# One load moved to a second DMA queue: source rows of the first batch on ScalarE's queue, the other loads reordered, the opening fillers regrouped

## The edit

ScalarE issues the two transfers of `src0` itself, right behind `x0` and ahead of its table load. SyncE skips `src0` and issues what is left in another order. The fillers, four groups before (12, 9, 3 and 8), are six groups (3, 4, 4, 8, 3 and 6), with two more events to wait for: the variance of the first target rows, and the raw statistics of the second. Nothing that is computed changes.

```diff
--- before.py
+++ after.py
@@ -38,7 +38,7 @@
 def program_steps():
 
     pe = [
-        ('keep', 12, 'x'), ('keep', 9, 'stats1'), ('keep', 3, 'rstd1'), ('xTa',), ('xTv',), ('keep', 8, ''), ('q1', 1), ('k1', 1), ('mT',), ('k1', 0),
+        ('keep', 3, 'x'), ('keep', 4, 'eps1'), ('keep', 4, 'rows0'), ('keep', 8, 'stats1'), ('keep', 3, 'rstd1'), ('xTa',), ('xTv',), ('keep', 6, ''), ('q1', 1), ('k1', 1), ('mT',), ('k1', 0),
         ('q1', 0), ('ff1', 3), ('max1', 0), ('v1', 1), ('ff1', 2), ('ff1', 1), ('ff1', 4), ('max1', 1), ('nm', 0, 0), ('v1', 0), ('ff1', 6),
         ('sT', 0, 1), ('sT', 0, 0), ('sc1', 0), ('sT', 1, 0), ('nm', 1, 0), ('v2', 0, 0), ('pv', 0, 0, 0), ('pv', 0, 0, 1), ('ff1', 0), ('k2', 0, 1),
         ('o3', 0), ('v2', 0, 2), ('k2', 0, 0), ('sc1', 1), ('xq', 0), ('ff2', 1, 1), ('q2', 0), ('pv', 1, 0, 1), ('pv', 1, 0, 0), ('sT', 1, 1),
@@ -69,9 +69,9 @@
         ('stats1', 1), ('stats1', 0), ('stats_s', 0), ('stats_s', 1), ('resid1',), ('stats2', 0), ('resid2',), ('stats2', 1), ('fin', 1), ('fin', 0),
     ]
     sp = [
-        ('load', 'x1'), ('load', 'x0'), ('load', 'wq1'), ('load', 'wk1'), ('load', 'src0'), ('load', 'wf1_1'), ('load', 'wf1_0'), ('load', 'wv1'),
-        ('load', 'src1'), ('load', 'wf1_2'), ('load', 'wk2'), ('load', 'wps'), ('load', 'wf2_3'), ('load', 'wf1_3'), ('load', 'wf2_1'),
-        ('load', 'wf2_0'), ('load', 'wv2'), ('load', 'rowb'), ('load', 'rowa'), ('load', 'wpe'), ('load', 'wf2_2'), ('load', 'wq2'), ('o3', 2),
+        ('load', 'x1'), ('load', 'x0'), ('load', 'src0'), ('load', 'wq1'), ('load', 'wk1'), ('load', 'wf1_1'), ('load', 'wv1'), ('load', 'wf1_0'),
+        ('load', 'src1'), ('load', 'wf1_2'), ('load', 'wf1_3'), ('load', 'wv2'), ('load', 'wk2'), ('load', 'wps'), ('load', 'rowa'), ('load', 'wf2_1'),
+        ('load', 'wq2'), ('load', 'rowb'), ('load', 'wf2_0'), ('load', 'wpe'), ('load', 'wf2_3'), ('load', 'wf2_2'), ('o3', 2),
         ('o3', 3),
     ]
     return pe, act, dve, pool, sp
@@ -348,6 +348,8 @@
             if pair_read(s, jp):
                 engine.held(i, *pair_read(s, jp))
 
+        by_row = [src[b:b + 1, :, :].rearrange("a (s c) n -> s (a c) n", c=3) for b in range(BG)]
+
         block = ctx.enter_context(nc.Block())
 
         @block.sync
@@ -366,13 +368,13 @@
                 loads[f"wf2_{n}"] = (wf2_sb[:, f, :], wf2[n:n + 1, :, :, :].rearrange("a p f c -> (a p) f c"))
             for s in sp_od.steps:
                 kind = s[0]
-                if kind == "load" and s[1] in ("src0", "src1"):
-
-                    b = int(s[1][-1])
-                    rows = src[b:b + 1, :, :].rearrange("a (s c) n -> s (a c) n", c=3)
+                if kind == "load" and s[1] == "src1":
+
+                    b = 1
+                    rows = by_row[b]
                     nc.sync.dma_start(xs[b][0:T, :, :], rows[0:T]).then_inc(s_load[s[1]], 16)
                     nc.sync.dma_start(xs[b][T:SC, :, :], rows[T:SC]).then_inc(s_load[s[1]], 16)
-                elif kind == "load" and s[1] != "x0":
+                elif kind == "load" and s[1] not in ("x0", "src0"):
                     dst, source = loads[s[1]]
                     nc.sync.dma_start(dst, source).then_inc(s_load[s[1]], 16)
                 elif kind == "o3" and s[1] >= BG:
@@ -422,6 +424,8 @@
             act = Arrivals(act)
             A = nc.scalar.activation
             nc.scalar.dma_start(tb[:, 0, :], x[0:1, :, :].rearrange("a t c -> (a t) c")).then_inc(s_load["x0"], 16)
+            nc.scalar.dma_start(xs[0][0:T, :, :], by_row[0][0:T]).then_inc(s_load["src0"], 16)
+            nc.scalar.dma_start(xs[0][T:SC, :, :], by_row[0][T:SC]).then_inc(s_load["src0"], 16)
             act.wait_ge(s_warm, 1)
             A(first[:, :], warm[:, 0:1], ACT.Exp).then_inc(s_first, 1)
             for s in act_od.steps:
@@ -672,7 +676,7 @@
                 i = M(xb[:, n % JJ, :].rearrange("p (a c) -> p a c", c=P), warm[:, :], warm[:, :].unsqueeze(1).broadcast_to([P, 512 // P, P]), start=True, stop=True)
             i.then_inc(s_set, 1)
 
-            gates = {"x": (s_load["x0"], 16), "stats1": (s_ve, 2), "rstd1": (s_rs, 2), "": None}
+            gates = {"x": (s_load["x0"], 16), "eps1": (s_ve, 1), "rows0": (s_bn, 2), "stats1": (s_ve, 2), "rstd1": (s_rs, 2), "": None}
             for s in pe_od.steps:
                 kind = s[0]
                 if kind == "keep":
```

## The computation

```python
x = layernorm(tgt, ln1); q, k, v = heads(x @ sa_wqkv)
wei = softmax(causal_and_padding_mask(q @ k.T * scale))
result = tgt + merge(wei @ v) @ sa_wproj + sa_bproj
xq = layernorm(result, ln2); xs = layernorm(src, ln2)
k2, v2 = heads(xs @ ed_wkv); q2 = heads(xq @ ed_wq)
result = result + merge(softmax(q2 @ k2.T * scale) @ v2) @ ed_wproj + ed_bproj
h = relu(layernorm(tgt, ln3) @ ff_w1 + ff_b1)
return result + (h @ ff_w2 + ff_b2)
```

## The kernel as it stood

| what | value |
|---|---|
| median of 3 runs | 78.81 us |
| the profiled execution's own time | 78.99 us |
| its span, slowest core | 77.5 us |
| spans of the 8 cores | 76.3 to 77.5 us |
| TensorE busy | 72.2 us (93%), clock 1.000 |
| VectorE, ScalarE busy | 48.9 us (63%), 41.5 us (54%) |
| chain that ended last: TensorE | 79% |
| chain that ended last: the transfer of the source rows | 10% |
| loads | 5.91 MB |

### Its profile

One profiled execution on the slowest core, in us unless ns is written; L12 is line 12 of the kernel. 1 busy time (PEld: TensorE's weight loads), 2 busy tenths in 40 slices (PEclk: granted clock), 3 DMA queues, 4 the chain that ended last, 5 costly groups with the idle time before them and its releaser, 6 DMA issues.

```text
span 77.5 us, 2090 instructions; the slowest of 8 cores (76.3 to 77.5 us)
## 1 busy us (share of the span) xinstructions
PE 72.2 (93%) x847; PEld 51.8 (67%) x847; DVE 48.9 (63%) x127; ACT 41.5 (54%) x67; POOL 10.3 (13%) x23
## 2 busy tenths in 40 slices
PE   2999997999999999999999999999999999999960
PEld 1368875877867766776775676867967776695810
DVE  3376947996950536558999993358898805324640
ACT  1502295096899980753536849545527767537100
POOL 4932004004015002300000020000000600000000
PEclk9999999999999999999999999999999999999999
DMA  0798999999960000000000000000000000010002
GB/s 0 231 137 234 241 290 268 321 371 304 251 221 11 8 0 0 0 0 8 0 0 0 4 0 0 0 0 8 0 8 0 0 0 8 0 58 2 8 0 59
DMA packets 3389, 5.91 MB, mean 76 GB/s; under 512 B 410, under 2 KB 970, under 8 KB 3380
## 3 DMA queue, kind: packets, MB, share of 16 engines
q1 hardware_dynamic: 3252, 5.66, 26.9%
q10 hardware_dynamic: 128, 0.11, 0.4%
HBM read 5.55 MB, written 0.23 MB: 75 GB/s over the span
## 4 chain that ended last, share of the span: by engine, by line
PE 79%; DMA 10%; DVE 3%; SPq 2%; issue 1%
PE misc L666 33%; DMA xs<-src 10%; PE xb L791 8%; PE pvb L842 8%; PE xb L811 6%; PE misc L863 5%; PE misc L874 5%; PE xb L764 3%; PE misc L718 2%; PE xb L774 2%; PE xb L804 2%; PE misc L842 2%; SPq L377 2%; DVE stats L502 1%; PE misc L855 1%
## 5 line engine op out<-in xcount | busy, mean ns | idle before, releaser
L490 ACT ACTIVATE prob<-xb 125x896 f32<-125x896 f32 (+1 forms) x16 | 13.8, 917 | 7.2 <-PE xb L811 6.9
L481 ACT ACTIVATE mcopy<-xb 112x1000 f32<-112x1000 f32 x6 | 6.0, 1004 | 7.4 <-PE xb L791 7.4
L404 POOL TENSOR_TENSOR rstd<-veps,mhalf 112x1 f32<-112x1 f32 (+1 forms) x6 | 4.0, 666 | 32.3 <-DVE veps L510 32.3
L625 DVE STREAM_TRANSPOSE ot<-pvb 128x512 f32<-128x512 f32 (+1 forms) x4 | 2.6, 650 | 9.0 <-PE pvb L842 6.5
L666 PE MATMUL misc<-xT,wf_sb 128*128 128x224 f32 x32 | 7.4, 363 | 0.3
L791 PE MATMUL xb<-k2t,q2z 32*112 32x250 f32 (+1 forms) x128 | 6.7, 334 | 0.2
L666 PEld LDWEIGHTS misc<-xT,wf_sb 128*128 128x128 f32 x32 | 5.7, 189 | 1.4 <-issue 1.1
L666 PE MATMUL misc<-wv_sb,xsT 128*125 128x256 f32 x24 | 6.6, 397 | 0.0
L842 PE MATMUL pvb<-prob,v 125*17 125x112 f32 (+1 forms) x208 | 6.3, 261 | 0.0
L791 PEld LDWEIGHTS xb<-k2t,q2z 32*112 32x112 f32 x128 | 4.6, 171 | 2.3 <-ACT mcopy L481 0.9
L666 PE MATMUL misc<-xsT,wk_sb 128*128 128x375 f32 x16 | 6.0, 495 | 0.0
(11 more groups left out here) (102 smaller groups left out, 123.2 us busy)
## 6 DMA issues: line engine op xcount, KB each, us to landing
wf_sb<-wf SPq DMA_DIRECT2D x8, 256.0 KB, 9.6
xs<-src SPq DMA_DIRECT2D x2, 336.0 KB
wk_sb<-wk SPq DMA_DIRECT2D x2, 256.0 KB, 8.0
wv_sb<-wv SPq DMA_DIRECT2D x2, 256.0 KB, 10.2
wq1v_sb<-wq1v SPq DMA_DIRECT2D x1, 266.5 KB, 3.9
wps_sb<-wps SPq DMA_DIRECT2D x1, 256.0 KB, 9.6
wpe_sb<-wpe SPq DMA_DIRECT2D x1, 256.0 KB, 10.9
wq_sb<-wq SPq DMA_DIRECT2D x1, 256.0 KB, 11.0
```

Source lines behind the costliest of these rows:

```text
L404: i = G.tensor_tensor(rstd[0:rows, w, b, 0:n], veps[0:rows, w, b, 0:n], mhalf[0:rows, 0:n], ALU.pow)
L481: act.held(A(mcopy[:, slot, :, :], xb[0:T, 2:4, 0:4 * SC], ACT.Copy), s_xf, upto(s_xf, (("max2", *s[1:]), 1))).then_inc(s_mc, 1)
L490: i = A(prob[0:n, slot_of(s, jp), :, :], xb[0:n, 2 * jp:2 * jp + 2, 0:MP * T], ACT.Exp, scale=SCALE)
```

## Forecast, written ahead of the run

TensorE, busy 93% of the span, was taken to bound the kernel, so only its opening waits count: -0.45 - 0.1 + 0.9 = +0.35 us, 79.15 us. Predicted 79.1 us, range 78.2 to 80.0.

## Timing with the edit

Slower: a run takes 1.2% more time than it did.

The changed kernel is slower: the ratio of its time to the kernel before is 1.0115, with a 95% interval of 1.0089 to 1.0142. On the 78.78 us of the kernel before that is 79.7 us.

A forecast was written before the change was run, and what follows sets the result against it.

The forecast's parts named there:

- the two queues share the engines: Opening loads: both queues share the same bandwidth, so source rows travel beside the k weights, delaying them 0 to 2.3 us.
- the k weights would come 1.2 us later: Before the k matmuls: weights 1.2 us later, 0.3 us in hand, so TensorE waits about 0.9 us.
- only the k weights would hold TensorE up: Opening: the only loss counted in the sum was TensorE's wait for the k weights, +0.9 us.
- the source rows would land near 7 us: Batch 0 source rows, on their own queue from about 1.5 us, land near 7 us instead of 10.7 us.
- the wait of 0.45 us ahead of the scores: Before the first scores: TensorE's wait, traced to late source rows, goes, giving -0.45 us and no more.
- two fillers fewer: Ahead of q: two fillers fewer, at 0.08 us each, give up to another 0.1 us.
- both gains together: Opening: the vanished wait before the first scores, -0.45 us, and two fillers fewer ahead of q, -0.1 us.
- The prediction's upper case: Opening loads: the k weights wait for all of the source rows, giving 80.1 us.
- the prediction's rival: Opening loads: two queues keep engines fuller, k weights land before 8.7 us, time 78.3 us; chance of faster 0.36.

## Looking back

### Why the prediction was right in its direction and short in its size

The main cause of the outcome, 1.0115 times the time before (79.7 us against 78.78 us): the 375 KB of source rows now travel beside the q and the k weights instead of behind them, the weights land later, and TensorE stands still for them ahead of its first scores. With the move of the source rows undone and all the rest of the change kept, the kernel took 78.75 us (0.9991, 0.9970 to 1.0012). With the move alone it took 1.0175 times the time before (1.0108 to 1.0241). The prediction had 79.1 us, 78.2 to 80.0 us as its range, and 0.47 on slower.

- That the two queues share the engines, so that what one gains in time the other loses: right. Between 4 and 5 us, on core 1 after the change, the engines' time is split as follows (packets, MB, share; q1 is SyncE's queue, q10 ScalarE's):

```profile
q1 hardware_dynamic: 48, 0.10, 50.7%
q10 hardware_dynamic: 27, 0.08, 45.6%
```

  The Trainium skill, page "DMA: Bandwidth & Descriptors", section "Issuing engines are not separate DMA queues", says that transfers issued by different engines run on the same 16 DMA engines and interleave. By that rule, the trace agrees: 50.7% and 45.6% of the engines' time.

- That the k weights would come 1.2 us later, with 0.3 us in hand, and hold TensorE for 0.9 us: the mechanism was right, the size too small for the core that sets the time. The 1.2 us was a choice between 0 and 2.3 us that no row of the kernel before gave, so that its mean came close is in part luck. As a mean it was nearly met: the landing went from 5.9 us after issue over the eight cores to 7.2 us over the seven at full clock, 1.3 us later. But the kernel ends with its slowest core, and on core 1 the k weights landed 8.3 us after issue, 1.9 us later than on the slowest core before (6.4). There k began at 10.39 instead of 8.66 us, 1.7 us later where 0.9 was forecast.

- That only the k weights would hold TensorE up: this step failed. The transfer ahead of them on the queue, the q weights, was delayed more: its landing went from a mean of 3.8 us after issue (3.4 to 4.5) to 6.2 us (5.2 to 7.2). It holds the gains and offsets with which ScalarE and VectorE evict the turned rows. On the slowest core before it had landed at 5.4 us and was read at 7.2 us, 1.8 us in hand; on core 2 after the change it landed at 8.7 us, q waited 1.65 us, and the k weights, when their turn came, were there. That core took 78.3 us. On core 1 (78.4 us) q waited 0.90 us too, but k would have had to wait until 10.26 us in any case. The prediction looked at the load with the least time in hand and not at every load that the rows would now travel beside.

- That the source rows would land near 7 us: too early. On core 1 ScalarE's queue still moved 0.02 MB between 8 and 9 us, and on core 3 VectorE waited for the rows until 11.60 us. On the other seven cores it did not matter, as VectorE came to the rows at 9.23 us at the earliest and did not wait.

- That the wait of 0.45 us ahead of the scores would go: right, for the cores that had it. The rows were there in time on seven of the eight cores. From the start of the k matmuls to that of the first scores it took 3.74 to 4.73 us before, over 4.3 us on three cores (1, 4 and 5), and 3.74 to 3.84 us after, on the seven cores at full clock. On the slowest core that is 0.65 us less (3.82 against 4.47).

- That two fillers fewer (small matmuls ahead of q whose result nobody reads) give up to 0.1 us: this step failed too. On core 4, which had none of the new waits, the q matmuls start 1.09 us behind the transposes both with eight fillers and with six (6.71 and 7.80 us, 6.94 and 8.03 us): what q waits for is the eviction. And the kernel with the new fillers and the rows in their old place is no faster than the kernel before.

The sum, redone from the slowest core before (4) and core 1 after: 1.73 us later at k, 0.65 us less from there to the first scores, so 1.08 us later at the first scores, where the forecast had 0.9 less 0.45 less 0.1, or 0.35 us. The two spans differ by 0.9 us (78.4 and 77.5). So the 0.6 us between the forecast of 79.1 us and the measured 79.7 us is mainly the delay of the k weights on the slowest core, which cost 0.8 us more than forecast. Against that, the stretch ahead of the scores gave back 0.65 us, 0.1 us more than the 0.55 us forecast for both gains together, and what follows the first scores took 0.2 us less (64.2 against 64.4 us). The prediction's upper case, k behind all of the source rows, is by its own terms 2.0 less 0.55, or 80.3 us, and not the 80.1 us that it gives.

That the loss does not need a second queue: with the source rows on SyncE's queue but ahead of the q weights, the kernel still lost 0.8% (1.0082, 1.0052 to 1.0111), with a wait of 1.42 us ahead of q on its slowest core. How much of the 1.15% is the order of the bytes and how much is two queues at work together is not shown. The traces speak for a share of the second: with two queues, cores 1, 2, 5 and 7 moved 0.62 to 0.65 MB of loads between 2 and 6 us and cores 0, 4 and 6 moved 0.93 MB, while with one queue all eight moved 0.66 to 0.81 MB in the kernel before and 0.70 to 0.82 MB with the rows first. So the prediction's rival, that two queues together move more, held on three cores (0, 4 and 6, whose k weights landed 6.1 to 7.0 us after issue, near the 5.0 to 6.4 us of before), and four others paid for more than the order of the bytes.

### What to carry to other kernels

A load moved to a second queue is moved ahead of everything that the first queue still holds, and all of that pays for its bytes. Before moving it, list every load that it will travel beside, with its landing and the moment at which its first reader (an eviction that needs a bias counts too) takes it; a load that lands early today is not safe if it is the next in line. Judge by the slowest core: the mean delay of the k weights was 1.3 us here, and that of the core which ended last 1.9 us.

### What the runs showed of the hardware that was not expected

**A second queue is not a way past a backlog.** With the source rows issued on ScalarE's queue at 6.3 us, when SyncE had issued eleven transfers, that queue moved nothing on core 0 until 10 us; VectorE could take the rows 9.9 us after the second of the two issues (16.48 less 6.62), TensorE waited 6.45 us, and the kernel took 86.4 us (1.0932). Issued at 1.5 us, with little ahead, the same transfers had half of the engines' time from 4 us on. The Trainium skill, page "DMA: Bandwidth & Descriptors", section "Queues, rings and completion order", says that each engine goes round between the queues that have work for it, switching at packets. In the half and half of 4 to 5 us the trace agrees; the 3.7 us (6.3 to 10 us) in which a queue with work issued moved nothing do not fit it, and the measurement decides; some 1.2 us of them may be the way from an issue to its first packets, which the first load of the changed kernel took on core 1 (issued at 1.06 us, first packets at 2.3 us). Where the transfers stood in the rest of that time, no run here shows.

**TensorE's clock fell behind the longer waits.** In the kernel with the rows issued late, TensorE of core 0 had nothing to do from 12.4 to 18.9 us. The windows 14 to 16, 16 to 18, 20 to 22 and 24 to 26 us, busy time of each engine and then the granted clock, the share of the transfers and their rate:

```profile
14.00:16.00 2.00, 0.00 (x0) 0.00 (x0) 0.00 (x0) 0.00 (x0) 0.00 (x0) 1.00 0.99 279
16.00:18.00 2.00, 0.00 (x0) 0.00 (x0) 1.45 (x7) 0.00 (x0) 0.00 (x0) 0.50 0.95 134
...
20.00:22.00 2.00, 2.00 (x19) 1.54 (x16) 1.38 (x3) 0.11 (x1) 0.00 (x0) 0.50 1.03 261
...
24.00:26.00 2.00, 2.00 (x38) 1.63 (x36) 0.70 (x6) 0.86 (x3) 1.53 (x2) 1.00 0.25 88
```

The granted clock went to 0.50, the lower of its two levels (1.2 GHz), and came back after work had run again. The first scores took 1.85 us there and the second ones, at 2.4 GHz, 1.05 us, so a wait in the opening can cost more than its length.

The changed kernel shows the same on core 3, which ended at 81.5 us. Its q matmuls waited 2.25 us and its k matmuls 1.72 us:

```profile
9.36 1.02 PE L670 MATMUL misc<-xT,wq1v_sb 128*128 128x224 f32 x4 [2.25 <-ACT xT L438]
12.10 1.83 PE L670 MATMUL misc<-xT,wk_sb 128*128 128x224 f32 x4 [1.72 <-DMA wk_sb<-wk]
```

The windows 8 to 10, 10 to 12 and 12 to 14 us, columns as above:

```profile
8.00:10.00 2.00, 0.64 (x3) 0.64 (x4) 1.13 (x4) 0.97 (x2) 0.00 (x0) 1.00 0.82 278
10.00:12.00 2.00, 0.39 (x3) 0.04 (x1) 1.43 (x5) 0.00 (x0) 0.00 (x0) 1.00 0.83 248
12.00:14.00 2.00, 1.90 (x7) 1.66 (x7) 1.15 (x7) 0.00 (x0) 0.70 (x1) 0.50 0.95 299
```

From k to the first scores it took 5.20 us there (17.30 less 12.10) and 3.82 us on core 1, so this core lost 1.4 us to the lower clock on top of its waits. The prediction had no such term, and the ratio of 1.0115 does not hold this cost. In 14 executions of the kernel before, no core had a mean clock under 0.994; whether the change makes such cores common, four executions cannot tell. Core 2 with one wait of 1.65 us, and core 1 with 0.90 and 0.48 us, kept the full clock.

**The same loads land at very different times on the eight cores.** In one execution of the changed kernel the 266 KB of q weights took from 5.2 to 7.2 us, all issued at 1.5 us. The cores fall into two groups there. Core 1, then core 4, 2 to 4 and 4 to 6 us, columns as above, the last is GB/s:

```profile
2.00:4.00 2.00, 2.00 (x7) 0.60 (x5) 0.55 (x2) 1.25 (x1) 2.00 (x5) 1.00 0.84 168
4.00:6.00 2.00, 1.99 (x13) 1.14 (x12) 1.46 (x7) 0.24 (x2) 0.56 (x2) 1.00 0.98 154
2.00:4.00 2.00, 2.00 (x7) 0.60 (x5) 0.55 (x2) 1.26 (x1) 2.00 (x5) 1.00 0.94 248
4.00:6.00 2.00, 2.00 (x13) 1.17 (x12) 1.49 (x7) 0.23 (x2) 0.56 (x2) 1.00 1.08 217
```

The engines of both are busy, and one moves 0.64 MB and the other 0.93 MB (0.62 to 0.65 MB on cores 1, 2, 5 and 7, 0.83 to 0.93 MB on the others). With only the move of the rows it is the same: 0.60 to 0.65 MB on cores 0, 2, 5 and 7, and 0.84 to 0.91 MB on the others. In the traces of the other four kernels, where the rows were not on the second queue in that time, every core moved 0.66 to 0.83 MB. Why the cores part in this way is not shown. The kernel's time is that of the core that was served last.
